# Experts' second layer in three rounded-operand products, split per slot, with x turned two slots ahead

### What does this kernel compute?

```python
logits = xf @ Wr.T
topv, idx = jax.lax.top_k(logits, K)                      # K = 2 of 8 experts
gate_k = jax.nn.softmax(topv, axis=-1)
gates = jnp.zeros(...).at[jnp.arange(T)[:, None], idx].add(gate_k)
h = jax.nn.relu(jnp.einsum('td,ehd->teh', xf, W1) + b1)   # first layer, 192 -> 768
y = jnp.einsum('teh,edh->ted', h, W2) + b2                # second layer, 768 -> 192
moe = jnp.einsum('te,ted->td', gates, y)
sh = jax.nn.relu(xf @ sW1.T + sb1) @ sW2.T + sb2
out = moe + 0.1 * K * sh
```

### What was edited?

The second layer takes h and its weights as rounded high and low parts. ScalarE writes the rounded h (`hs_hi`) and the rounded weights of the slot's expert, VectorE subtracts to get the low parts. High and low weights lie side by side (384 columns), so one wide matmul does high-by-high and high-by-low, and a narrow one of 192 columns adds low-by-high. y has two halves that VectorE adds on top of each other, in its own pair of PSUM banks by parity. The second layer of a slot follows its first layer in the same step, x is turned two slots ahead into two sets of tiles, and slot 0 is an ordinary step behind the shared expert.

```diff
+    w2_of_slot = [Floor(nc, at)(f"w2_of_slot{i}", [P, HK, 2 * EMB], F32R) for i, at in enumerate((softmax_at, qk_at))]
+    xs_t_pair = (xs_t, Packed(after_softmax, "xs_t_1", HT))
+    Y_BANKS = ((0, 1), (5, 7))
 # ScalarE
+        def h_hi_out(s, b):
...
+            least(act, y_done, 2 * s)
+            act.wait_ge(h_done, HP * s + b + 1)
+            act.activation(flat(hs_hi)[:, SLOT * 2 * b:SLOT * 2 * (b + 1)], h_pair(b), ACT.Relu).then_inc(h_hi_ready, 1)
+        def w2_hi_out(s, par):
+            e = act.value_load(slot_expert[0:1, bass.ds(s, 1)], min_val=0, max_val=NE - 1)
...
+            least(act, y_done, 2 * s - 2)
+            act.activation(w2_of_slot[par][:, :, 0:EMB], w2[:, bass.ds(e, 1)].rearrange("p a c n -> p (a c) n"), ACT.Copy).then_inc(w2_hi, 1)
         def step(s, par, half):
-            h_out(s, par, 0)
+            h_hi_out(s, 0)
+            if not isinstance(s, int) or s > 0:
+                y_out(s - 1)
+            h_hi_out(s, 1)
+            w2_hi_out(s + 1, 1 - par)
+            h_hi_out(s, 2)
             w1_out(s + 1)
-            x_t_out(s + 1)
-            h_out(s, par, 2)
-            y_out(s - 1)
+            x_t_out(s + 2, par)
 # TensorE
-        def y(s, par, e):
-            pe.wait_ge(h_by_act, 2 * s + 2)
-            pe.wait_ge(h_by_dve, s + 1)
-            for j in range(2):
-                least(pe, y_plain_ready, 2 * s + j - 1)
-                for c in range(HK):
-                    m = pe.matmul(psum[:, j, 0:EMB], h_t[par][:, c, P * j:P * j + P],
-                                  w2[:, bass.ds(e, 1), c, :].rearrange("p a n -> p (a n)"), start=(c == 0), stop=(c == HK - 1))
-                m.then_inc(y_done, 1)
+        def y(s, par):
+            pe.wait_ge(w2_hi, s + 1)
+            pe.wait_ge(w2_lo, s + 1)
+            for chunks in ((0, 1, 2, 3), (4, 5)):
+                pe.wait_ge(h_lo_ready, HP * s + chunks[-1] // 2 + 1)
+                for j in range(2):
...
+                    for c in chunks:
+                        wide = (psum[:, Y_BANKS[par][j], 0:2 * EMB], hs_hi[:, c, t], w2_of_slot[par][:, c, :])
+                        narrow = (psum[:, Y_BANKS[par][j], 0:EMB], hs_lo[:, c, t], w2_of_slot[par][:, c, 0:EMB])
+                        first, then = (narrow, wide) if c == HK - 1 else (wide, narrow)
+                        pe.matmul(*first, start=(c == 0), stop=False)
+                        m = pe.matmul(*then, start=False, stop=(c == HK - 1))
...
         def step(s, par, half):
-            before = expert(s - 1)
-            h(s)
-            turn_x(s + 1, 1 - par, half + par)
-            y(s - 1, 1 - par, before)
+            h(s, par)
+            turn_x(s + 2, par, half + 1)
+            y(s, par)
 # VectorE
+        def h_lo_out(s, b):
+            cols = slice(SLOT * 2 * b, SLOT * 2 * (b + 1))
+            dve.wait_ge(h_hi_ready, HP * s + b + 1)
+            dve.scalar_tensor_tensor(flat(hs_lo)[:, cols], h_pair(b), 0.0, flat(hs_hi)[:, cols].bitcast(F32), ALU.max, ALU.subtract).then_inc(h_lo_ready, 1)
+        def w2_lo_out(s, par):
+            e = dve.value_load(slot_expert[0:1, bass.ds(s, 1)], min_val=0, max_val=NE - 1)
+            dve.wait_ge(w2_hi, s + 1)
+            dve.tensor_tensor(w2_of_slot[par][:, :, EMB:2 * EMB], w2[:, bass.ds(e, 1)].rearrange("p a c n -> p (a c) n"),
+                              w2_of_slot[par][:, :, 0:EMB].bitcast(F32), ALU.subtract).then_inc(w2_lo, 1)
         def y_out(...):   # for each half j of the slot
+                dve.tensor_tensor(y_slot[:, j, 0, :], psum[:, Y_BANKS[par][j], 0:EMB],
+                                  b2[:, bass.ds(e, 1), :].rearrange("p a n -> p (a n)"), ALU.add).then_inc(y_half_ready, 1)
+                dve.wait_ge(y_half_ready, 2 * s + j + 1)
+                dve.tensor_tensor(y_slot[:, j, 0, :], psum[:, Y_BANKS[par][j], EMB:2 * EMB], y_slot[:, j, 0, :], ALU.add).then_inc(y_plain_ready, 1)
         def step(s, par, half):
-            h_out(s, par)
+            if not isinstance(s, int) or s > 0:
+                y_out(s - 1, 1 - par)
+            h_lo_out(s, 0)
+            h_lo_out(s, 1)
+            w2_lo_out(s + 1, 1 - par)
+            h_lo_out(s, 2)
             w1_out(s + 1)
-            x_lo_of_slot(s + 1)
-            y_out(s - 1)
+            x_lo_of_slot(s + 2, par)
```

More of the change, by code:

```diff
@@ L47 @@
 SLOTS = (T * TOPK) // SLOT + NE - 1
+TABLE = SLOTS + 2
 ROW = EMB + 2
@@ L69, in declare @@
         b_gau=[1, EMB], w_route=[P, 2, NE], w1=[NE, P, 3, HID], w2=[P, NE, HK, EMB], b2=[1, NE * EMB],
-        ws1=[P, 3, HID], ws2=[P, HK, EMB], bs2=[1, EMB], consts=[P, 2 * P + 2 * NE + SLOTS + 2],
+        ws1=[P, 3, HID], ws2=[P, HK, EMB], bs2=[1, EMB], consts=[P, 2 * P + 2 * NE + TABLE + 1],
     )
@@ L172, in tower @@
     logits_all = kept("logits_all", [P, NT, NE])
-    consts = kept("consts_sb", [P, 2 * P + 2 * NE + SLOTS + 2])
+    consts = kept("consts_sb", [P, 2 * P + 2 * NE + TABLE + 1])
     ident, tri = consts[:, 0:P], consts[:, P:2 * P]
@@ L176, in tower @@
     region_starts = consts[:, 2 * P + NE:2 * P + 2 * NE]
-    slot_starts = consts[:, 2 * P + 2 * NE:2 * P + 2 * NE + SLOTS + 1]
-    not_bias_hi = consts[:, 2 * P + 2 * NE + SLOTS + 1:2 * P + 2 * NE + SLOTS + 2]
+    slot_starts = consts[:, 2 * P + 2 * NE:2 * P + 2 * NE + TABLE]
+    not_bias_hi = consts[:, 2 * P + 2 * NE + TABLE:2 * P + 2 * NE + TABLE + 1]
     b_conv = kept("b_conv_sb", [P, 2])
@@ L260, in tower @@
     after_qkv = Floor(nc, qkv_at)
-    h_t_at = after_qkv.at
     hs_hi = after_qkv("hs_hi", [P, HK, HT], F32R)
     hs_lo = after_qkv("hs_lo", [P, HK, HT], F32R)
-    h_t = [Floor(nc, at)(f"h_t{i}", [P, HK, SLOT]) for i, at in enumerate((softmax_at, h_t_at))]
+    w2_of_slot = [Floor(nc, at)(f"w2_of_slot{i}", [P, HK, 2 * EMB], F32R) for i, at in enumerate((softmax_at, qk_at))]
     bs2 = after_qkv("bs2_sb", [P, EMB])
@@ L268, in tower @@
     gate = after_qkv("gate", [P, 3, NT])
[L269 to L274, removed]
+    meta = after_qkv("meta", [P, TABLE, 2, 2])
+    past = after_qkv("past", [1, TABLE, NE])
+    slot_expert_f = after_qkv("slot_expert_f", [1, TABLE])
+    slot_expert = after_qkv("slot_expert", [1, TABLE], I32)
+    slot_row_f = after_qkv("slot_row_f", [1, TABLE])
+    slot_row = after_qkv("slot_row", [1, TABLE], I32)
     padded_i = after_qkv("padded_i", [1, NE], I32)
@@ L375, in tower @@
     w1_by_act, w1_by_dve = sem("w1_by_act"), sem("w1_by_dve")
-    h_done, h_by_act, h_by_dve = sem("h_done"), sem("h_by_act"), sem("h_by_dve")
-    y_done, y_plain_ready, y_ready = sem("y_done"), sem("y_plain_ready"), sem("y_ready")
+    h_done, h_hi_ready, h_lo_ready = sem("h_done"), sem("h_hi_ready"), sem("h_lo_ready")
+    y_done, y_half_ready, y_plain_ready, y_ready = sem("y_done"), sem("y_half_ready"), sem("y_plain_ready"), sem("y_ready")
+    w2_hi, w2_lo = sem("w2_hi"), sem("w2_lo")
     tokens_ready, added, pool_passed = sem("tokens_ready"), sem("added"), sem("pool_passed")
@@ L440, in slots @@
         assert (SLOTS - 3) % 4 == 0
+        step(0, 0, 0)
         step(1, 1, 0)
@@ L576, in _ @@
             load(2 * i + 3, 1)
+        sp.wait_ge(x_turned, SLOTS)
+        sp.wait_ge(meta_ready, SLOTS)
+        load(SLOTS + 1, 0)
         sp.wait_ge(out_stored, 16 * HALVES)
@@ L737, in _ @@
         take_meta(0, 0, 0)
-        add_rows(0, 0, 0)
         slots(pool, add_rows)
@@ L1082, in _, with x_t_out @@
         last(G - 1)
-        def x_t_out(s):
+        def x_t_out(s, par):
             act.wait_ge(x_turned, s + 1)
-            least(act, h_done, HK // 2 * s)
-            act.activation(xs_t.hi[:], psum[:, RANKS, 0:SLOT], ACT.Copy).then_inc(x_t_hi, 1)
-            for part in (xs_t.both[0:TAIL], xs_t.rest[0:TAIL]):
+            least(act, h_done, HP * s - HP)
+            x = xs_t_pair[par]
+            act.activation(x.hi[:], psum[:, RANKS, 0:SLOT], ACT.Copy).then_inc(x_t_hi, 1)
+            for part in (x.both[0:TAIL], x.rest[0:TAIL]):
                 act.activation(part, psum[0:TAIL, RANKS, SLOT:2 * SLOT], ACT.Copy).then_inc(x_t_hi, 1)
[L1091 to L1094, removed]
+        def h_hi_out(s, b):
+            if isinstance(s, int) and s == 0:
+                act.wait_ge(ys_done, HS * HALVES)
+            least(act, y_done, 2 * s)
+            act.wait_ge(h_done, HP * s + b + 1)
+            act.activation(flat(hs_hi)[:, SLOT * 2 * b:SLOT * 2 * (b + 1)], h_pair(b), ACT.Relu).then_inc(h_hi_ready, 1)
         def y_out(s):
@@ L1105, in w1_out @@
             e = act.value_load(slot_expert[0:1, bass.ds(s, 1)], min_val=0, max_val=NE - 1)
-            least(act, h_done, HK // 2 * s)
+            least(act, h_done, HP * s)
             for now, i in ((ws1.hi, 0), (ws1.both, 2)):
                 act.activation(now[:], w1[:, bass.ds(4 * HID * e + HID * i, HID)], ACT.Copy).then_inc(w1_by_act, 1)
-        def step(s, par, half):
-            h_out(s, par, 0)
+        def w2_hi_out(s, par):
+            e = act.value_load(slot_expert[0:1, bass.ds(s, 1)], min_val=0, max_val=NE - 1)
```

(82 more changed lines are left out.)

### What does the profiler show before the change?

How to read it: one execution, slowest core, us unless ns; L and a number is a source line. 1 busy time by engine, 2 the same in 40 slices (tenths; PEclk the granted TensorE clock), 3 DMA queues, 4 the chain that set the end, 5 groups by cost and what they waited for, 6 DMA issues and landing times.

```text
span 975.9 us, 19605 instructions
## 1 busy us (share of the span) xinstructions
PE 893.2 (92%) x5994; PEld 824.5 (84%) x5995; DVE 586.9 (60%) x1200; ACT 476.1 (49%) x950; POOL 325.6 (33%) x416
## 2 busy tenths in 40 slices
PE   5888999989999898998889889989999999999993
PEld 3667878878888787887879889979999999999993
DVE  3666768676786867679676487744444444444441
ACT  4445455453645545364234346435555555555551
POOL 3011031131302213130253577404444444454543
PEclk9998999999999999999989999999999999999997
DMA  8510042060603209521422568922333333333332
GB/s 265 168 66 1 1 161 84 15 228 0 243 0 137 107 0 345 207 77 36 152 98 74 182 221 253 323 61 38 50 50 48 52 54 49 51 49 49 49 50 23
DMA packets 57670, 100.36 MB, mean 103 GB/s; under 512 B 10545, under 2 KB 45970, under 8 KB 55698
## 3 DMA queue, kind: packets, MB, share of 16 engines
q1 hardware_dynamic: 40386, 78.79, 24.6%
q0 software_dynamic: 15456, 18.75, 10.7%
q10 hardware_dynamic: 1792, 2.36, 0.7%
HBM read 73.27 MB, written 49.09 MB: 125 GB/s over the span
## 4 chain that ended last, share of the span: by engine, by line
PE 55%; DVE 16%; issue 14%; POOL 5%; ACT 4%; DMA 3%; SPq 2%; POOLq 0%; DVEq 0%; ACTq 0%
PE psum L136 19%; PE psum L1133 15%; PE psum L1581 13%; PE psum L1424 5%; DMA out<-y_slot,tokens 2%; DVE rope L1721 2%; DVE row_max L1661 2%; SPq L460 1%; POOL out L734 1%; DVE u_t L1716 1%; ACT x L838 1%; DVE hs_lo L1955 1%; DVE probs L1664 1%; DVE att L1683 1%; DVE inv_sum L1679 1%
## 5 line engine op out<-in xcount | busy, mean ns | idle before, releaser
L1581 PE MATMUL psum<-w_sb,h_t 128*128 x936 | 158.6, 326 | 0.0
L734 POOL DMA_INDIRECT out<-y_slot,tokens x78 | 127.7, 1637 | 86.5 <-ACT y_slot L1101 51.0
L1581 PEld LDWEIGHTS psum<-w_sb,h_t 128*128 128x128 f32 x936 | 151.2, 190 | 0.2 <-issue 0.2
L136 PE MATMUL psum<-xs_t_hi,ws_hi 128*128 128x256 f32 x330 | 100.2, 304 | 7.8 <-DVE hs_lo L1955 2.6
L136 PE MATMUL psum<-xs_t_rest,ws_rest 97*128 97x256 f32 x330 | 94.2, 285 | 0.0
L136 PE MATMUL psum<-xs_t_lo,ws_hi 128*128 128x256 f32 x330 | 93.5, 283 | 0.0
L136 PE MATMUL psum<-xs_t_both,ws_both 128*128 128x256 f32 x330 | 93.4, 283 | 0.0
L136 PE MATMUL psum<-xs_t_hi,ws_lo 128*128 128x256 f32 x330 | 92.9, 282 | 0.0
L611 POOL TENSOR_TENSOR coef<-coef,minus_half 128x4 f32<-128x4 f32 x8 | 8.2, 1021 | 250.0 <-DVE coef L1699 250.0
L2139 DVE TENSOR_SCALAR h_t<-psum 128x512 f32<-128x512 f32 x39 | 27.0, 692 | 79.4 <-PE psum L136 79.4
L1108 ACT ACTIVATE ws_hi<-w 128x768 fp32r x40 | 33.8, 845 | 80.8 <-PE psum L136 80.8
(11 more groups left out here) (276 smaller groups left out, 2461.3 us busy)
## 6 DMA issues: line engine op xcount, KB each, us to landing
slot_rows<-pad_rows SPq DMA_DIRECT2D x8, 3104.0 KB, 14.4
w_sb<-patches SPq DMA_DIRECT2D x7, 1536.0 KB, 6.5
x_slot<-slot_rows SPq DMA_DIRECT2D x40, 194.0 KB
w_raw<-w SPq DMA_DIRECT2D x15, 384.0 KB, 4.7
w_sb<-w POOLq DMA_DIRECT2D x8, 576.0 KB, 6.4
w_sb<-w SPq DMA_DIRECT2D x9, 384.0 KB, 5.2
out_rows<-h_of_groups SPq DMA_DIRECT2D x16, 192.0 KB, 3.8
out<-out_rows SPq DMA_DIRECT2D x16, 192.0 KB, 2.2
```

Of the source, the lines that this page charges most:

```text
L136: m = pe.matmul(out, stationary[i], moving[i], start=(i == 0), stop=(i == 4))
L734: pool.indirect_dma_start(out=d["out"], out_offset=bass.IndirectOffsetOnAxis(ap=tokens[:, j:j + 1], axis=0), in_=y_slot[:, j, 1, :], in_of ...
L1581: m = pe.matmul(psum[:, j, 0:EMB], h_t[par][:, c, P * j:P * j + P], w2[:, bass.ds(e, 1), c, :].rearrange("p a n -> p (a n)"), start=(c == ...
```

### What were the times without the change?

| | before |
|---|---|
| median of 3 runs | 973.65 us (972.91 to 980.59) |
| profiled execution: its time, its span | 977.76 us, 975.9 us |
| mean granted TensorE clock | 0.975 |
| TensorE matmul busy | 893.2 us (92%) |
| VectorE busy | 586.9 us (60%) |
| ScalarE busy | 476.1 us (49%) |
| GpSimd busy | 325.6 us (33%) |

### What was expected?

The prediction took a ScalarE and VectorE chain to bound each slot: 8.3 us, about 8.6 with hand-offs and loads, against 7.93; 0.67 us times 39 slots adds 26 us, giving 1000 us, range 978 to 1014.

### Did it help?

New time over old: 1.0225, so slower.

| | before | after |
|---|---|---|
| median | 975.91 us (972.91 to 980.59, 4 runs) | 999.25 us (995.67 to 1000.67, 4 runs) |
| profiled execution: its span | 975.9 us | 998.8 us |
| TensorE matmul busy | 893.2 us | 899.6 us |
| VectorE busy | 586.9 us | 704.5 us |
| ScalarE busy | 476.1 us | 531.3 us |

The ratio is 1.0225, 95% interval 1.0192 to 1.0257: the change makes the kernel 23 us slower. The last row is the median of the intervals between the first rounding of x of successive slots on ScalarE; 39 times 0.56 us is 22 us, so nearly all of the loss lies in the slots.

What follows compares the result with a forecast made beforehand.

Steps and rivals of the forecast that it cites:

- Slower, by about 25 us: Whole kernel: 0.67 us more per slot, all on the path that sets the end; 1000 us, slower by over 1% at 0.77.
- A chain of eviction, gate multiplies, second eviction, rounding, subtraction, last low part and weight copies: One chain per slot through ScalarE and VectorE before TensorE's next first layer: 8.3 us, about 8.6 with hand-offs and loads.
- hand-offs and loads: In the slot's chain: hand-offs and loads of the expert's number bring 8.3 us to about 8.6, an estimate.
- the gate multiplies: On ScalarE, queued behind the first eviction and ahead of the second: 1.01 us of the slot's chain.
- the last low part of h: On VectorE, between the weights' low part and the two weight copies: 0.65 us of the slot's chain.
- rounding by elements alone: Rounding 1152 weights after the second eviction: some 1.25 us, estimated by elements from that eviction.
- The scatter loop stays at 7.8 us or so: With better overlap of rounding and copies, the period falls to this loop's 7.8 us, ending at 969 us; faster: 0.09.
- 39 slots times 0.67 us: Loss over all slots: 8.6 against 7.93 us adds 0.67 us, times 39 slots 26 us.
- TensorE's own sum falls to 7.4 us: TensorE's work per slot, 7.93 us before, falls to some 7.4 us through the shorter second layer.
- TensorE waits 1.2 us a slot: TensorE, held by the chain through ScalarE and VectorE, waits about 1.2 us a slot.
- The second layer: On TensorE: twelve wide and twelve narrow rounded matmuls take about 3.3 us, against 3.8 for the fp32 second layer.

### Why was the prediction right in its total and wrong in several steps?

The kernel is 23 us slower (975.9 to 999.3 us) because the expert's second-layer weights are split in every slot. With that splitting alone left out, the kernel took 973.8 us where the kernel before took 978.8 on the same chip: the loss is gone. The splitting costs twice. It lengthens a chain through ScalarE, VectorE and TensorE to 8.14 us a slot, where TensorE alone needed 7.93, and its subtraction, which reads two SBUF tensors, holds up a GpSimd cast in the scatter loop, which then paces the slots at 8.49 us.

- **Slower, by about 25 us, since TensorE's saving is off the path.** Right: 1000 us forecast, 999.25 measured. The critical chain of the kernel after holds no TensorE.
- **A chain of eviction, gate multiplies, second eviction, rounding, subtraction, last low part and weight copies, 8.6 us a slot.** The chain is there, but its size failed: with one of the two scatters per slot left out, which frees the engines of the landing, a slot took 8.14 us. The forecast added up durations to 8.3 us and put 0.3 us on top for hand-offs and loads. In that run the same instructions took 7.80 us; their hand-offs and loads took 0.78 us, more than forecast, 0.44 of it from VectorE's last weight copy to TensorE's next first layer; and 0.45 us came off, because instructions behind each other on one engine start about 0.1 us before the one ahead ends. The term most too large was the gate multiplies, 1.01 us forecast and 0.79 measured: the 1.01 us held a wait between the two, each of which takes 0.46. Two terms don't come out of the rows named for them, though they change little: 0.65 us for the last low part of h is the time of a weight copy there (measured 0.68), and rounding by elements alone is 1.35 us, not 1.25 (measured 1.17).
- **The scatter loop stays at 7.8 us or so, a floor only.** Wrong, and it made up what the chain lacked. The loop grew to 8.5 us: the cast between its two scatters took some 1.6 us in most slots instead of 0.77, and it ended 0.01 to 0.04 us after VectorE's subtraction in all 35 slots in which the two overlapped. With the subtraction replaced by VectorE work as long, on PSUM and one SBUF tensor, a slot's two casts fell from 0.88 to 0.48 us in the mean, the period to 8.17 us and the kernel to 987 us. The gate multiply carries this wait into the chain: it stands between two evictions on ScalarE, and waits for the landing.
- **39 slots times 0.67 us.** 0.56 us was measured: 0.21 us from the chain of the engines and 0.35 us from the scatter loop. The total came near by luck: one term was too large and the other left out.
- **TensorE's own sum falls to 7.4 us, and TensorE waits 1.2 us a slot.** Nearly. With the splitting left out and the gated rows in two sets, TensorE was the whole critical chain from 820 to 838 us and the period 7.68 us; slots in which it waited for nothing took about 7.55, 0.37 less than before. The second layer took 3.51 us (3.77 before, and 3.3 forecast, which the 24 fp32 passes of 0.16 us named for it don't give by themselves): a wide and a narrow matmul together take 0.285 us, 12 times 3.4 us, and the switches between banks and sets of chunks come on top. In the kernel after, TensorE then loses 0.94 us a slot, the difference of 8.49 and 7.55.

Moving the casts out of the loop gave 991.5 us and 8.38 us a slot: the scatter loop was off the path, but VectorE's weight copy then took 0.77 instead of 0.55 us beside GpSimd's scatter issue. These 0.22 us are nearly the 0.24 by which 8.38 exceeds 8.14, but that the one makes the other was not isolated.

### What carries over to other kernels?

Operands made ready once per tile turn a saving on TensorE into work for VectorE and ScalarE: here TensorE's own sum fell by 0.37 us a slot and the period grew by 0.56, while splitting the weights of all experts ahead, room permitting, might leave the saving (not tried). Before a busy engine is given more work, look for loops of other engines that are nearly as long as the bottleneck, and for VectorE instructions that read only SBUF and meet GpSimd work in such a loop. When a chain is summed, take start-to-start distances from a timeline rather than durations: they hold the overlaps and the hand-offs.

### What did the runs show of the hardware that was not expected?

A VectorE subtraction of two SBUF tensors (1.36 us) held a GpSimd cast of one number per partition until its end: 1.61 us instead of 0.77. It ended with the subtraction however long it took: with one of a slot's two scatters left out and with the gated rows in two sets as well, 68 casts of 0.77 to 1.98 us ended 0.01 to 0.04 us after it. VectorE work of 1.49 us in three instructions, with one input in PSUM, did not hold it (0.78 us). A VectorE copy with a single SBUF input can do the same: with the casts moved ahead of the loop, GpSimd's copy of the slot's gates and token numbers took 0.94 instead of 0.77 us beside the second weight copy, and ended 0.02 to 0.04 us after it in all 35 slots looked at. The Trainium skill, "SBUF — State Buffer", section "🔬 SBUF: two separate sides", calls the shared ports an exclusive lock rather than a split of bandwidth; a cast that ends with the subtraction, and isn't merely slower, agrees.
